# A transformer layer on eight cores: the low-rank sum one up unit later, and the first scores from another key block

### What is the reference?

```python
qkv = x @ w_qkv.T + b_qkv;  q, k, v = split(qkv, 3)
context = softmax(q @ k.T / sqrt(2048)) @ v
x = layernorm(x + context @ w_out.T + b_out)
# dequant(q, s) = (q - 7.5) * s, one scale s for 64 weights
y1 = x @ dequant(w_up_q, w_up_scale).T + b_up + x @ w_up_lora_a @ w_up_lora_b
x2 = relu(y1)
y2 = x2 @ dequant(w_down_q, w_down_scale).T + b_down + x2 @ w_down_lora_a @ w_down_lora_b
x = layernorm(x + y2)
```

### Which lines change?

The score order of query tile 0 becomes 2, 3, 0, 1. Its first matmul waits for 31 evictions of each half instead of 32, and the 32nd is waited for ahead of the last of the 16 matmuls of the first block. The matmul that sums the low-rank partials is issued after up unit 1 (and after the transposes of tile 7) instead of after unit 0; ScalarE's copy of the tile 7 transposes comes ahead of its copy of the sum.

```diff
         def key_blocks(qt):
-            return (0, 1, 2, 3) if qt < 2 else (2, 3, 0, 1)
+            return (0, 1, 2, 3) if qt == 1 else (2, 3, 0, 1)
...
                 if qt == 0:
-                    t.wait_ge(ev_t0, 32)
-                    t.wait_ge(ev_t1, 32)
+                    t.wait_ge(ev_t0, 31)
+                    t.wait_ge(ev_t1, 31)
...
                     for c in range(DC):
+                        if qt == 0 and i == 0 and c == DC - 1:
+
+                            t.wait_ge(ev_t0, 32)
+                            t.wait_ge(ev_t1, 32)
                         m = mm(4 * (qt % 2) + kb, qk_v[:, c, qt * 128:(qt + 1) * 128],
...
                     if hf == 0 and u < 2:
                         norm_transposes(6 + u)
-                    if u == 0:
+                    if u == 1:
                         t.wait_ge(ac_l1, 5 * hf + 4)
                         mm(b1, s_sm[:, :], s_tp[:, :], True, True).then_inc(pe_l1, 1)
...
                 if hf == 0:
                     norm_transposed(6)
+                    norm_transposed(7)
                 a.wait_ge(pe_l1, 2 * hf + 2)
                 a.activation(s_t[:, :], bank(b1), AF.Copy).then_inc(ac_l1, 1)
-                if hf == 0:
-                    norm_transposed(7)
```

### What does the profiler show before the change?

How to read it: one execution, slowest core, us unless ns; L and a number is a source line. 1 busy time by engine, 2 the same in 40 slices (tenths; PEclk the granted TensorE clock), 3 DMA queues, 4 the chain that set the end, 5 groups by cost and what they waited for, 6 DMA issues and landing times.

```text
span 1618.0 us, 19863 instructions; the slowest of 8 cores (1614.4 to 1618.0 us)
## 1 busy us (share of the span) xinstructions
PE 1594.8 (99%) x7876; PEld 724.0 (45%) x7876; DVE 811.4 (50%) x619; ACT 217.9 (13%) x286; POOL 132.7 (8%) x124
## 2 busy tenths in 40 slices
PE   7999999999999999999999999999999999999997
PEld 3444444444444444544444444444444444444443
DVE  2221012331111124658886657777766666799932
ACT  2000001220001100342321100000141212100001
POOL 7011000000403100003330000000000000000000
PEclk9999999999999999999999999999999999999999
DMA  9969931016465522012334222232254332323301
GB/s 142 161 109 162 166 70 24 1 41 152 74 128 127 105 52 59 27 48 83 104 93 119 84 70 74 66 86 77 88 153 141 91 95 85 91 92 111 99 33 78
DMA packets 63995, 148.03 MB, mean 91 GB/s; under 512 B 7968, under 2 KB 18336, under 8 KB 57760
## 3 DMA queue, kind: packets, MB, share of 16 engines
q0 software_dynamic: 14080, 51.26, 19.5%
q1 hardware_dynamic: 48672, 89.20, 18.3%
q10 hardware_dynamic: 1152, 6.29, 1.1%
HBM read 189.59 MB, written 8.39 MB: 122 GB/s over the span
## 4 chain that ended last, share of the span: by engine, by line
PE 98%; DMA 1%; DVE 0%; issue 0%; ACT 0%; POOL 0%; DVEq 0%; ACTq 0%; POOLq 0%
PE ps L330 96%; DMA s_ch<-wq 1%; PE ps L404 0%; PE ps L542 0%; PE ps L464 0%; PE ps L526 0%; PE ps L536 0%; PE ps L394 0%; POOL s_xq L247 0%; POOL s_ch L248 0%; ACT s_tp L653 0%; DVE s_bn L715 0%; ACT s_h L599 0%; PE ps L505 0%; ACT s_xt L589 0%
## 5 line engine op out<-in xcount | busy, mean ns | idle before, releaser
L330 PE MATMUL ps<-s_xt,s_w 128*128 128x512 bf16 x2048 | 447.3, 380 | 0.0
L703 DVE SCALAR_TENSOR_TENSOR s_w<-s_q,s_su 128x2048 bf16<-128x2048 int8 x128 | 318.1, 2499 | 125.5 <-PE ps L330 120.4
L330 PEld LDWEIGHTS ps<-s_xt,s_w 128*128 128x128 bf16 x2048 | 199.3, 98 | 245.9 <-issue 10.0
L709 DVE SCALAR_TENSOR_TENSOR s_w<-s_q,s_sd 128x2048 bf16<-128x2048 int8 x112 | 254.2, 2288 | 76.4 <-PE ps L330 76.4
L330 PE MATMUL ps<-s_w,s_x2a 128*128 128x512 bf16 x896 | 194.9, 379 | 0.0
L330 PE MATMUL ps<-s_w,s_x2b 128*128 128x512 bf16 x896 | 194.5, 379 | 0.0
L330 PEld LDWEIGHTS ps<-s_w,s_x2b 128*128 128x128 bf16 x896 | 87.7, 98 | 105.7
L330 PEld LDWEIGHTS ps<-s_w,s_x2a 128*128 128x128 bf16 x896 | 87.1, 98 | 106.1 <-issue 2.0
L330 PE MATMUL ps<-s_xq,s_ch 128*128 128x512 bf16 x512 | 113.4, 383 | 11.9 <-DMA s_ch<-wq 10.4
L330 PE MATMUL ps<-s_qt,s_ch 128*128 128x512 bf16 x512 | 111.9, 379 | 0.0
L330 PE MATMUL ps<-s_ch,s_ctx 128*128 128x512 bf16 x512 | 111.5, 379 | 0.0
(11 more groups left out here) (94 smaller groups left out, 830.9 us busy)
## 6 DMA issues: line engine op xcount, KB each, us to landing
s_q<-upq SPq DMA_DIRECT2D x128, 256.0 KB, 2.7
s_q<-dnq SPq DMA_DIRECT2D x128, 256.0 KB, 2.6
s_ch<-wk POOLq DMA_DIRECT2D x8, 1024.0 KB, 31.6
s_ch<-xn POOLq DMA_DIRECT2D x8, 1024.0 KB, 9.7
s_h<-xres SPq DMA_DIRECT2D x8, 1024.0 KB, 14.9
s_ch<-wv POOLq DMA_DIRECT2D x8, 1024.0 KB, 9.6
s_ch<-wo POOLq DMA_DIRECT2D x8, 1024.0 KB, 10.0
s_su<-ups SPq DMA_DIRECT2D x64, 128.0 KB, 2.1
```

The costliest lines, as they stand in the source:

```text
L330: return t.matmul(bank(b), w, x, start=first, stop=last)
L703: v.scalar_tensor_tensor(wu_v[n % NW], qu_v[p % NQ], 7.5, s_su[k % 2][:, (i % 2) * 128:(i % 2) * 128 + 128].unsqueeze(1).to_broadcast([128 ...
L709: v.scalar_tensor_tensor(ld_v[n - LAST] if n >= LAST else wd_v[n % NW], qd_v[p % NQ], 7.5, s_sd[:, db * 512:(db + 1) * 512].unsqueeze(1).t ...
```

### How long did it take before?

| | before |
|---|---|
| time, median of 3 runs | 1619.94 us |
| time of the profiled execution | 1619.57 us |
| its span, slowest core (6) | 1618.0 us |
| spans of cores 0 to 7 | 1617.3, 1617.0, 1616.9, 1614.4, 1617.4, 1616.5, 1618.0, 1615.0 us |
| TensorE (PE) busy | 1594.8 us, 99% |
| VectorE (DVE), ScalarE (ACT), GpSimd (POOL) busy | 50%, 13%, 8% |
| chain that ended last | PE 98%, DMA 1% |

### Did it help?

The edit hardly moved the run time (-0.28%).

| | before | after |
|---|---|---|
| time, median | 1619.9 us | 1615.23 us |
| ratio to before, 95% interval | | 0.9972 [0.9962, 0.9981] |
| time of the profiled execution | 1619.57 us | 1614.88 us |
| its span, slowest core | 1618.0 us (core 6) | 1613.2 us (core 1) |
| spans of all cores | 1614.4 to 1618.0 us | 1611.3 to 1613.2 us |

A forecast was written before the change was run, and what follows sets the result against it. TensorE was taken to bound the kernel; gains of 3.8 us (core 6) or 2.1 us (core 0) plus 0.9 us everywhere end the slowest core about 3.7 us earlier: 1616.2 us, range 1613.0 to 1619.0 us.

The forecast's parts named there:

- TensorE sets the end: Whole kernel: the chain of waits lies on TensorE for 98% of the span, so both gains should reach the end.
- unit 1 would cover the copies: Low-rank sum, first token half: unit 1 starts at once, its 3.6 us covering the 2 us the copies still run.
- unit 2 would cover the sum's own copy: Before unit 3, first to need the sum: unit 2 still lies ahead; two ScalarE copies of 1 us each fit.
- The way to a slower kernel that the prediction feared: Wait moves behind unit 2, clock falls on every core: core 0 loses 1.7 us, about 1621 us; over 2% slower 0.01.
- 1.67 us on core 6: Unit 1 behind the low-rank wait: 5.30 us against 3.63 us at granted clock 0.66; core 0 stays at 1.00.
- 0.9 us for the scores: Before the first scores: starting with key blocks 2 and 3 removes the last fold eviction's wait, 0.9 us on every core.
- 2.1 us for the wait ahead of the sum: Low-rank sum, first token half: TensorE stands still 2.1 us for four ScalarE copies; core 0 gains 2.1 us.
- 0.7 us for the clock: Slowest core's share of the 1.67 us clock loss behind the low-rank wait, core 0 being taken as slowest afterwards.

### Why was the prediction right, and where its sum was short?

**The cause.** Two waits of TensorE are gone, 2.1 us for ScalarE's copies ahead of the low-rank sum and 0.9 us for the last eviction of the fold ahead of the first scores, with the low clock that followed the first on some cores, and nothing later gives the time back. The kernel went from 1619.9 to 1615.23 us, ratio 0.9972 [0.9962, 0.9981]. With the score order and its later wait alone the kernel became about 1.1 us faster (ratio 0.9993), with the low-rank sum one unit later alone about 3.4 us (0.9979); together these are the 4.5 us of the whole change. The first ratio's interval (0.9983 to 1.0003) also allows no gain at all, but from the first matmul with `s_bk`, ahead of both places, to its end each group of cores took 1.1 to 1.2 us less with the score part alone, and with the whole change cores took 3.3 to 5.6 us less.

**TensorE sets the end.** The prediction read this from the chain of waits, 98% of which was TensorE, and took each stretch's gain to the end. It held in both directions: with four more ScalarE copies ahead of the sum, so that TensorE waited 4.5 instead of 2.1 us, the kernel became about 3.4 us slower (ratio 1.0021 [1.0012, 1.0030]).

**The low-rank sum finds its copies done one unit later.** The prediction said that unit 1 would cover the copies, and that unit 2 would cover the sum's own copy. Both held: the copies end 1.3 us before the transposes ahead of the sum start, and `s_t` is ready some 2.3 us before unit 3 needs it. The stretch from the first low-rank partial to the first use of `s_t` fell to 16.8 to 16.9 us on every core, from 19.1 to 19.2 us on five cores and 20.8 to 20.9 us on three. The way to a slower kernel that the prediction feared, the wait turning up again behind unit 2, didn't come. The copy of the last transposes, which now runs ahead of the sum's copy on ScalarE, wasn't tried by itself; the sum's copy, which follows it, ends with that slack to spare.

**The clock.** The prediction put 1.67 us on core 6 down to a granted clock that fell behind the 2.1 us in which TensorE stood still (the gap), and none on core 0. With the gap kept but filled with nine unneeded matmuls, so that TensorE worked while the sum waited, the clock stayed at 1.00 on all eight cores, that same stretch was 19.1 to 19.2 us on all of them, and the time fell by about 1.1 us (ratio 0.9993 [0.9981, 1.0005], which also allows no gain at all). From the first matmul with `s_bk` to the end, cores 1, 4 and 6 had taken 1458.3 to 1459.2 us; now no core took more than 1457.6 us. So the standing still, not the low-rank work, lets the clock fall. In the kernel before, the weight loads of unit 1 behind the gap, on core 6, start 0.43 us apart, half the normal rate, and the granted clock from 702.7 to 706.1 us is 0.51, so the clock there is the lower of its two levels, 1.2 instead of 2.4 GHz (the timeline of the kernel before, from the sum that ends the gap):

```profile
702.28 0.38 PE L330 MATMUL ps<-s_tp,s_sm 128*128 128x512 bf16 x1 [2.10 <-ACT s_tp L653]
...
703.18 0.15 PEld L330 LDWEIGHTS ps<-s_xt,s_w 128*128 128x128 bf16 x1 [0.28 <-issue]
703.61 0.15 PEld L330 LDWEIGHTS ps<-s_xt,s_w 128*128 128x128 bf16 x1 [0.28 <-issue]
704.03 0.15 PEld L330 LDWEIGHTS ps<-s_xt,s_w 128*128 128x128 bf16 x1 [0.28 <-issue]
```

The page "TensorE: Matmul & The Clock Gate" of the Trainium skill (section "Wait — 56ns, not 53.3ns?") gives 426.7 ns from start to start for 512 columns at the low clock and 215.7 ns at the high one. The trace agrees: 0.43 us here, and 3.45 us for 16 matmuls, 0.216 us each, in the unit after the change (from its first start at 697.85 us to the transposes at 701.30 us).

**The score order.** The prediction gave 0.9 us. The stretch from the first matmul with `s_bk` to the first softmax transpose went from 107.9 us (108.0 us on one core) to 106.8 us on every core, with the whole change and with the score part alone. The first block of scores no longer needs a bank that is being emptied, and its 16th matmul comes some 3 us after its first, by when both evictions are long done.

**The sum was short by 0.8 to 1.0 us.** It said 3.7 us and 1616.2 us; 4.5 us by the ratio and 4.67 us by the medians came. It was added up from 0.9 us for the scores, 2.1 us for the wait ahead of the sum and 0.7 us for the clock, and all three were too small. First, both waits were taken from the idle time, which runs from the modelled end of the last instruction; the time that TensorE loses runs from the moment when the next could have started. On core 6 the 33 fold matmuls from 231.71 us, at 0.216 us each, would have let the scores start at 238.83 us; they started at 239.94 us, so 1.1 us were lost, where the list of waits has 0.9:

```profile
231.71 7.29 PE L330 MATMUL ps<-s_qt,s_ch 128*128 128x512 bf16 x33
239.94 6.42 PE L330 MATMUL ps<-s_xq,s_qk 128*128 128x512 bf16 x29 [0.94 <-DVE s_qk L760]
```

Ahead of the sum it was 2.26 us (the transposes started at 699.12 us and fill 0.90 us from start to start, and the sum started at 702.28 us), where the list has 2.1. Second, the slowest core after the change was taken to be core 0, which had kept its clock, so that only 0.7 of the 1.67 us counted. Filling the wait showed about 1.1 us from that term alone, with an interval that is wide. By these sizes the sum is 1.1 + 2.3 + 1.1 = 4.5 us. The mechanism held; only the sizes were off.

**Left open.** Why the gap of 2.1 us let the clock fall on cores 1, 4 and 6 in the kernel before, on cores 2, 5, 6 and 7 with the score part alone, and not on the rest, no run shows. Nor does one show whether the group of transposes right ahead of the gap has a part in the fall; the gap was only tried behind them.

### What carries over to other kernels?

When one engine sets the end for nearly the whole span, look down the list of its few waits on other engines: a matmul that needs a chain of small copies may be issued one unit of independent work later, and a block of work can begin with the operands and the banks that were ready first. Price such a wait from start to start, not by the idle column, and add the slow matmuls behind it if the granted clock falls there on some of the cores. Since the slowest core sets the time, a loss that hits only some of them can still show in it, when one of those is the slowest.

### What did the runs show of the hardware?

Behind a standstill of TensorE of 2.1 us the granted clock fell on three of eight cores (four of eight with the score part alone, which has the same wait), behind one of 4.5 us on all eight; behind the 0.17 us left in the filled wait, and the 0.9 us ahead of the scores in the kernel before (clock 1.00 on all cores from 236 to 246 us), on none. The fall cost 1.6 to 1.7 us behind the shorter wait and 1.3 to 2.4 us behind the longer one, so a wait of 2.1 us took up to 3.9 us from a core.
